# State-space phases rounded once for four heads in a tile without repeated rows

## The chip, the cores and the metric

One core of one Trainium2 chip runs the whole program. The metric is device time in microseconds of one execution. The kernel before took 1458.82 us, the median of 3 runs (1457.29 to 1459.02).

## What is computed

A two-layer decoder over x of 16 sequences, 56 steps and 256 channels. Layer 0 is a gated scan, a cross-attention and a mixture of experts. Layer 1 is a state-space layer with 64 heads (the part that the change touches), a latent cross-attention over 1500 context rows and a quantised feed-forward layer. The state-space layer, cut to what matters:

```python
dt = softplus(dt_raw + dt_bias)                       # 64 heads
a = exp(-exp(A_log) * dt)
Bh = rms(Braw) + B_bias ; Ch = rms(Craw) + C_bias     # 64 states, per head through the bias
phi = cumsum(dt, axis=1)[..., None] * rope_freqs      # 32 frequencies per head
Bh = rope(Bh, phi) ; Ch = rope(Ch, phi)               # v1*cos(phi) - v2*sin(phi), v1*sin(phi) + v2*cos(phi)
h = a_t * h + u_t B_t ;  y_t = h . C_t                # scan over 56 steps
```

The phase phi belongs to a head and one of its 32 frequencies; both halves of the 64 states (the even and the odd ones) use the same phase. It can be many turns long, so it is brought to a fraction of one turn before a sine is taken of it.

## The kernel before, in words

Everything runs from one program per engine, written out by hand with semaphores. The scan is replaced by a product of matrices per head: decay between any two steps, times B.C between these steps, times u. The heads go in 32 pairs (`NP2`); the partitions of a tile are the two heads of a pair times 64 states, its 896 columns (`BT`) are 16 sequences times 56 steps. Pairs are numbered 0 to 31; four pairs make one trip of a hardware loop (`SSM_TRIPS`, pairs 4 to 23), and the pairs before and after are written out.

For one pair `hp` the work is:

- SyncE, `ssm_load_time` (L370 to L378): two DMAs broadcast the cumulated time of each of the two heads from HBM (`t_scr`) to 64 partitions of `frac`, which has two slots. They wait until the sines of pair hp-2 have read the slot (`m_sin`).
- ScalarE, `ssm_turns` (L1281 to L1285): multiplies by the frequency in turns (`fcol`, 128 partitions).
- VectorE, `ssm_rotation` (L1606 to L1613): rounds into `turn` and subtracts, which leaves the fraction in `frac`.
- ScalarE, `ssm_sines` (L1287 to L1295): Abs (L1292), Sin (L1293) and cosine (L1294) into `cs` and `sn`. It waits for the fraction and for the products of pair hp-2 (`m_pr`), and then counts `m_sin` up.
- VectorE, `ssm_products` (L1615 to L1627): four scalar-tensor-tensor operations (L1624) and an addition (L1627) make the rotated B and C.
- TensorE, `ssm_mix` (L880): B.C into two banks of PSUM, which wait for the decay product of the pair before (`m_mt`).
- VectorE, `ssm_decay` (L1634): the product with the decays, which ScalarE has made by exponentials for four pairs at a time, in every fourth step (`ssm_decay_exp`, L1308).
- TensorE, `ssm_y` (L896); ScalarE copies y out for two pairs at a time (L1300); SyncE stores it (L403). SyncE also loads u (L397) and, every fourth step, the rows of the decays (L385, L387).

The order on each engine is the order of the code. In step k VectorE does products(k+1), decay(k), rotation(k+3); ScalarE does in even steps the copy of y, in step 4n+3 four exponentials, then turns(k+3) and sines(k+3); SyncE's issues stand in the order of `ssm_sync`: time of pair k+5, u of pair k+3, the decay rows in every fourth step, y in every second. SyncE waits in that order too, so an issue stands behind the waits of those ahead of it.

Of the kernel before, what the change touches and what calls it, by code (L numbers as in the profile page):

```python
# [18 lines left out]
P = 128  # L19
# [23 lines left out]

SSM_CONSTS = 15
SSM_UNITS = {0: (0, 1), 1: (2, 3), 24: (4, 5), 25: (6, 7), 28: (8, 9), 29: (10, 11), 30: (12, 13), 31: (14, 15)}
# [37 lines left out]
def decoder(nc, A, out):  # L83
    with ExitStack() as ctx:
# [32 lines left out]
        dconst = sb("dconst", [DK, P + NT])  # L117
        fcol = sb("fcol", [P, NP2])
        bias = sb("bias", [P, 4, NH // 2])
# [68 lines left out]
        dtt = sb("dtt", [P, PAIRS, NH], where=p4)  # L188
        turn = sb("turn", [P, BT], where=p4)
        frac = sb("frac", [P, 2, BT], where=p4)  # L190
        sn = sb("sn", [P, 2, BT], where=p4)
# [126 lines left out]
        m_pr, m_dd, m_dm, m_ex = (sem("ssm_" + n) for n in ("products", "decay_rows", "decay_mm", "decay_exp"))  # L318
        m_tbc = [sem(f"ssm_time_bcast_{n}") for n in range(2)]
        m_uh = [sem(f"ssm_u_loaded_{n}") for n in range(4)]  # L320
        m_ys = [sem(f"ssm_y_stored_{n}") for n in range(2)]
# [20 lines left out]
        def _(sp):  # L342
# [27 lines left out]

            def ssm_load_time(hp, slot):

                if not isinstance(hp, int) or hp >= 2:
                    sp.wait_ge(m_sin, hp - 1)
                for h2 in range(2):
                    h = 2 * hp + h2
                    src = t_scr[h:h + 1] if isinstance(hp, int) else t_scr[bass.ds(h, 1)]
                    sp.dma_start(frac[64 * h2:64 * h2 + 64, slot, :], src.broadcast_to((64, BT))).then_inc(m_tbc[slot], 16)  # L378

# [36 lines left out]
            ssm_load_time(0, 0)  # L416
            ssm_load_time(1, 1)
            sp.wait_ge(d_cum, 3)
# [7 lines left out]
            ssm_load_decay(0)  # L426
            for hp in (2, 3, 4):
                ssm_load_time(hp, hp % 2)
            for hp in range(4):
# [3 lines left out]
            with sp.Fori(0, SSM_TRIPS) as j:  # L433
                for d in range(4):
                    ssm_load_time(4 * j + (9 + d), (d + 1) % 2)
# [91 lines left out]
        def _(g):  # L527
# [639 lines left out]
        def _(act):  # L1167
# [112 lines left out]

            def ssm_turns(hp, slot, nth):  # L1281

                act.wait_ge(m_tbc[slot], 32 * nth)
                f = fcol[:, hp:hp + 1] if isinstance(hp, int) else fcol[:, bass.ds(hp, 1)]
                act.activation(frac[:, slot, :], frac[:, slot, :], ACT.Copy, scale=f).then_inc(m_tu, 1)  # L1285

            def ssm_sines(hp, slot):  # L1287

                act.wait_ge(m_fr, hp + 1)
                if not isinstance(hp, int) or hp >= 2:  # L1290
# [37 lines left out]
            ssm_std(3)  # L1328
            ssm_sines(0, 0)
            ssm_sines(1, 1)  # L1330
            ssm_scalar(-1)
            for k in range(4):
                ssm_scalar(k)
            with act.Fori(0, SSM_TRIPS) as j:
                own.enter(j, 8)
                for d in range(4):
                    if d % 2 == 0:
                        ssm_copy_y(2 * j + (1 + d // 2), (1 + d // 2) % 2, j + (1 + d // 2))
                    if d == 3:
                        for n in range(4):  # L1340
                            ssm_decay_exp(4 * j + (8 + n), n, False)
                    ssm_turns(4 * j + (7 + d), (d + 3) % 2, 2 * j + ((7 + d) // 2 + 1))
                    ssm_sines(4 * j + (7 + d), (d + 3) % 2)
            own.leave(SSM_TRIPS)
# [90 lines left out]
        def _(v):  # L1435
# [170 lines left out]

            def ssm_rotation(hp, slot):

                v.wait_ge(m_tu, hp + 1)
                if not isinstance(hp, int) or hp >= 1:  # L1610
                    v.wait_ge(m_fr, hp)
                own.step(v.tensor_scalar(turn[:], frac[:, slot, :], ROUND, -ROUND, ALU.add, ALU.add))
                v.tensor_tensor(frac[:, slot, :], frac[:, slot, :], turn[:], ALU.subtract).then_inc(m_fr, 1)  # L1613

# [35 lines left out]
            ssm_inputs_scaled(1)  # L1650
            ssm_vector(-3)
            ssm_inputs_scaled(2)
            ssm_norm(2)
            ssm_inputs_scaled(3)
            ssm_vector(-2)
            ssm_norm(3)
# [8 lines left out]
            with v.Fori(0, SSM_TRIPS) as j:  # L1665
                own.enter(j, 12)
                for d in range(4):
                    k = 4 * j + (4 + d)
                    ssm_products(k + 1, (d + 1) % 2)
                    ssm_decay(k, d % 2, d)  # L1670
                    ssm_rotation(k + 3, (d + 3) % 2)
            own.leave(SSM_TRIPS)
# [213 lines left out]
def layouts(inp):  # L1886
# [33 lines left out]
    L["Wmo"] = inp["L1_attn_W_out"]  # L1920
    L["fcol"] = np.tile(inp["L1_attn_rope_freqs"], (1, 2)).reshape(NH // 2, P).T
    bb, cb = inp["L1_attn_B_bias"], inp["L1_attn_C_bias"]
# [4 lines left out]
    L["nw"] = inp["L1_attn_norm_w"].reshape(DI // P, P).T  # L1927
    L["sgn"] = (np.where(np.arange(P) % DS < DS // 2, -1.0, 1.0) / (2 * np.pi)).astype(f).reshape(P, 1)
    row, when = np.arange(DK)[:, None], np.arange(NT)[None, :] % T
# [45 lines left out]
```

## Time and profile before

| | |
|---|---|
| median of 3 runs | 1458.82 us (1457.29 to 1459.02) |
| the profiled execution, its own time | 1458.15 us |
| its span | 1456.4 us |
| TensorE matmul busy | 1190.9 us, 82% of the span |
| VectorE busy | 1009.9 us, 69% |
| ScalarE busy | 567.5 us, 39% |
| GpSimd busy | 492.1 us, 34% |
| mean granted TensorE clock | 0.887 |

The profiled execution is 0.67 us below the median. An engine's share is over the whole program, whose stages have different limits: the state-space stage lies from about 300 to 650 us. In the groups of instructions the number after the bar is busy time and mean duration of one, then the idle time ahead of them with what ended it. An "x2" in a timeline is two instructions merged, and its time runs from the start of the first to the end of the last; neighbouring VectorE instructions overlap by some 0.08 us. "SPq" rows are SyncE's DMA issues: the time of the issuing, not of the transfer.

### The profile page before, as it was taken

The page shows a single profiled execution, that of the slowest core. Times are in us where ns is not written, and L with a number is a line of the kernel's source. Part 1 is how long each engine was busy: PE and PEld are TensorE (multiplying, and loading weights), DVE is VectorE, ACT ScalarE, POOL GpSimd, SP SyncE. Part 2 cuts the span into 40 slices and gives each one's busy share as a digit, 9 for nine tenths or more (in the row PEclk, how much of TensorE's full clock was granted, in tenths as well). Part 3 has the DMA queues.
Part 4 walks back from the last instruction along what each step waited for, and adds up shares of the span by engine and source line. Part 5 has one row for each costly group of instructions (what it writes and reads, how often), then busy time and mean ns, then how long its engine had stood idle before and what let it go on. Part 6 is the DMA issues. An engine that isn't in the chain of part 4 may idle for free.

```text
span 1456.4 us, 29553 instructions
## 1 busy us (share of the span) xinstructions
PE 1190.9 (82%) x11136; PEld 585.4 (40%) x11136; DVE 1009.9 (69%) x1353; ACT 567.5 (39%) x900; POOL 492.1 (34%) x326
## 2 busy tenths in 40 slices
PE   6777879886565567576999979999999999999981
PEld 3566435333454455442444423333333333333340
DVE  4665464568799999745566656777777777788348
ACT  3222221255666667621232224444444444444410
POOL 1000000400000000000655527777677777776500
PEclk9796899987767777788999969999999999999995
DMA  7000000022122222112111100000000000000000
GB/s 240 1 1 1 0 1 1 0 55 62 49 68 70 76 70 71 42 61 62 51 52 51 40 11 11 12 11 11 11 11 11 11 21 11 11 0 0 1 11 25
DMA packets 39053, 47.38 MB, mean 33 GB/s; under 512 B 14092, under 2 KB 29484, under 8 KB 38996
## 3 DMA queue, kind: packets, MB, share of 16 engines
q1 hardware_dynamic: 38740, 46.55, 11.4%
q8 instruction: 41, 0.67, 0.2%
q14 instruction: 16, 0.13, 0.0%
q10 hardware_dynamic: 256, 0.03, 0.0%
HBM read 40.72 MB, written 3.72 MB: 31 GB/s over the span
## 4 chain that ended last, share of the span: by engine, by line
PE 38%; DVE 19%; POOL 18%; issue 16%; ACT 7%; POOLq 1%; DVEq 0%; DMA 0%; ACTq 0%; SPq 0%
POOL psm L597 7%; POOL psm L600 4%; PE PS L983 4%; PE PS L992 3%; PE PS L1066 3%; DVE rotc L1624 2%; DVE rotb L1624 2%; PE PS L1088 2%; POOL kvr L587 2%; PE PS L764 2%; PE PS L1056 2%; PE PS L1003 2%; PE PS L768 2%; POOL kvr L588 2%; POOL kvp L582 1%
## 5 line engine op out<-in xcount | busy, mean ns | idle before, releaser
L1409 ACT ACTIVATE pe<-PS 125x448 f32<-125x448 f32 x384 | 202.4, 547 | 267.1 <-PE PS L1057 253.7
L1750 DVE TENSOR_REDUCE rmp<-PS 112x1 f32<-112x500 f32 x384 | 234.6, 671 | 56.5 <-PE PS L1043 56.5
L1066 PE MATMUL PS<-pe,kvr 125*64 125x448 f32 x768 | 187.1, 566 | 3.2 <-ACT pe L1409 3.2
L597 POOL TENSOR_TENSOR psm<-pe 125x896 f32<-125x896 f32 x64 | 134.9, 2108 | 121.6 <-ACT pe L1409 121.1
L880 PE MATMUL PS<-rotc,rotb 64*64 64x56 f32 x4096 | 100.5, 278 | 72.0 <-DVE sq L1634 67.5
L1056 PE MATMUL PS<-qb,khi 128*125 128x448 f16 x384 | 149.7, 390 | 2.2 <-DMA qb<-rmn 2.2
L600 POOL TENSOR_TENSOR psm<-psm,pe 125x896 f32<-125x896 f32 x64 | 133.0, 2077 | 41.2 <-ACT pe L1409 38.9
L1057 PE MATMUL PS<-qb,klo 65*125 65x448 f16 x384 | 136.7, 356 | 0.0
L566 POOL MEMSET pick<- 128x128 f32 x1 | 0.2, 208 | 388.2 <-DVE xT L1689 388.2
L880 PEld LDWEIGHTS PS<-rotc,rotb 64*64 64x64 f32 x4096 | 95.5, 191 | 86.2 <-issue 86.2
L1043 PE MATMUL PS<-khi,qb 64*112 64x500 f16 x384 | 112.1, 430 | 3.6 <-DVE qb L1742 3.2
L1703 DVE TENSOR_TENSOR cn<-PS,rqt 96x448 f32<-96x448 f32 x128 | 69.4, 611 | 57.6 <-PE PS L992 57.6
L1056 PEld LDWEIGHTS PS<-qb,khi 128*125 128x125 f16 x384 | 51.8, 135 | 111.7 <-ACT pe L1409 52.6
L617 POOL TENSOR_TENSOR cn<-cn 96x448 f32<-96x448 f32 x64 | 70.3, 1128 | 65.4 <-PE PS L1003 65.4
L1043 PEld LDWEIGHTS PS<-khi,qb 64*112 64x112 f16 x384 | 35.4, 126 | 128.1 <-DVE rmp L1750 87.8
L1771 DVE RECIPROCAL rden<-PS 128x448 f32<-128x448 f32 x16 | 47.3, 2957 | 39.2 <-PE PS L1083 39.2
L1066 PEld LDWEIGHTS PS<-pe,kvr 125*64 125x64 f32 x768 | 38.1, 135 | 74.5 <-ACT pe L1409 42.0
L1292 ACT ACTIVATE cs<-frac 128x896 f32<-128x896 f32 x32 | 30.4, 951 | 71.2 <-DVE frac L1613 71.2
L1729 DVE TENSOR_TENSOR klo<-PS,khi 64x500 f16<-64x500 f32 x48 | 31.8, 670 | 37.2 <-ACT khi L1390 36.9
L1057 PEld LDWEIGHTS PS<-qb,klo 65*125 65x125 f16 x384 | 52.8, 137 | 8.6 <-issue 3.6
L983 PE MATMUL PS<-xn,lwq 128*128 128x448 f32 x128 | 54.4, 569 | 0.0
L556 POOL MEMSET dtc<- 64x1024 f32 x1 | 0.9, 944 | 151.3 <-DVE xT L1565 151.3
(297 smaller groups left out, 2099.2 us busy)
## 6 DMA issues: line engine op xcount, KB each, us to landing
frac<-time_scratch SPq DMA_DIRECT2D x64, 224.0 KB, 3.6
kvx<-in_ctx_dram SPq DMA_DIRECT2D x16, 375.0 KB
uh<-ua SPq DMA_DIRECT2D x32, 64.0 KB, 3.3
lwq<-in_Lwq_dram SPq DMA_DIRECT2D x16, 128.0 KB, 2.1
lwo<-in_Lwo_dram SPq DMA_DIRECT2D x16, 128.0 KB, 2.1
y_scratch<-yo SPq DMA_DIRECT2D x64, 28.0 KB
yT<-y_scratch SPq DMA_DIRECT2D x4, 448.0 KB, 4.8
lwc<-in_Lwc_dram SPq DMA_DIRECT2D x16, 96.0 KB, 2.0
```

The lines of the kernel that those rows point to most:

```text
L597: g.tensor_tensor(psm[:, k % 2, :, :], tiles[0], tiles[1], ALU.add).then_inc(c_pa, 1)
L600: g.tensor_tensor(psm[:, k % 2, :, :], psm[:, k % 2, :, :], tiles[2], ALU.add).then_inc(c_pa, 1)
L617: ins = g.tensor_tensor(rot[:, hf, r, :], rp4[:, hf, 2 * r, :], rp4[:, hf, 2 * r + 1, :], ALU.add)
L880: mm = pe.matmul(PS[64 * b2:64 * b2 + 64, h2, i * T:(i + 1) * T], rotb[rows, slot, n, b * T:b * T + TP], rotc[rows, slot, 0, b * T:(b + 1) ...
L983: mm = pe.matmul(bank(hf), lwq[:, slot, c, :], xn[:, c, hf::2, 0:T], start=c == 0, stop=c == KC - 1)
L1043: pe.matmul(PS[0:2 * T, j, 0:S // 3], (qb2, qb3)[n % 2][rows, slot, 2 * T * k:2 * T * (k + 1)], khi[rows, slot, j * (S // 3):(j + 1) * (S ...
L1056: pe.matmul(PS[0:KP, 3 + n % 3, 0:NT], khi[:, slot, keys], qb1[:, slot, cut], start=True, stop=False)
L1057: pe.matmul(PS[0:KP, 3 + n % 3, 0:NT], klo[:, slot, keys], qb2[:, slot, cut], start=False, stop=True).then_inc(c_sm, 1)
L1066: mm = pe.matmul(PS[DC * hf:DC * hf + DC, 6, 0:NT], kvr[:, slot, j, DC:2 * DC], pe3[:, (2 * j + hf) % 6, :], start=j == 0, stop=j == KT - 1)
L1409: act.activation(pe3[:, n % 6, :], PS[0:KP, 3 + n % 3, 0:NT], ACT.Exp).then_inc(c_ex, 1)
L1703: ins = v.tensor_tensor(cols(rp4[:, hf, n, :]), bank(2 + 2 * hf + r, rows=slice(0, RQ)), rqt[:, k:k + 1, :].broadcast_to((RQ, HB, T)), ALU ...
L1750: v.tensor_reduce(rmp[:, n:n + 1], PS[0:2 * T, n % 3, 0:S // 3], AX, ALU.max).then_inc(c_mr, 1)
```

## The change

The time is now spread over a tile `quart` for four heads: 4 heads times 32 frequencies fill 128 partitions with no row repeated (before, each phase stood twice, once for each half of the states). `quart` takes the place of the first half of `yT`, which is unused until the stage's end, and has two slots. The frequency product and the rounding are done there, once for two pairs. Then four DMAs, from SBUF to SBUF, 32 partitions each, spread the fraction of a pair to the four quarters of `frac`. What was folded into the frequency (the sign and 1/2pi) moves: 1/2pi is multiplied in once on GpSimd (`TURN`), and the sign goes into the bias and into the normalised B and C. The core of the diff:

```diff
-        fcol = sb("fcol", [P, NP2])
+        fcol = sb("fcol", [P, NP2 // 2])
+        quart = yT[:, 0:2, :]
+        m_du = [sem(f"ssm_frac_spread_{n}") for n in range(2)]
@@ SyncE
-            def ssm_load_time(hp, slot):
-                if not isinstance(hp, int) or hp >= 2:
-                    sp.wait_ge(m_sin, hp - 1)
-                for h2 in range(2):
-                    h = 2 * hp + h2
-                    src = t_scr[h:h + 1] if isinstance(hp, int) else t_scr[bass.ds(h, 1)]
-                    sp.dma_start(frac[64 * h2:64 * h2 + 64, slot, :], src.broadcast_to((64, BT))).then_inc(m_tbc[slot], 16)
+            def ssm_load_time(q, slot, nth):
+                if not isinstance(q, int) or q >= 2:
+                    sp.wait_ge(m_du[1], nth)
+                    sp.sem_inc(s_gate, 1)
+                for r in range(4):
+                    h = 4 * q + r
+                    src = t_scr[h:h + 1] if isinstance(q, int) else t_scr[bass.ds(h, 1)]
+                    sp.dma_start(quart[32 * r:32 * r + 32, slot, :], src.broadcast_to((32, BT))).then_inc(m_tbc[slot], 16)
+            def ssm_spread(hp, slot, quad):
+                sp.wait_ge(m_fr, quad + 1)
+                sp.sem_inc(s_gate, 1)
+                if not isinstance(hp, int) or hp >= 2:
+                    sp.wait_ge(m_sin, hp - 1)
+                for h2 in range(2):
+                    rows = slice(64 * (slot % 2) + 32 * h2, 64 * (slot % 2) + 32 * h2 + 32)
+                    for part in range(2):
+                        at = 64 * h2 + 32 * part
+                        sp.dma_start(frac[at:at + 32, slot % 2, :], quart[rows, slot // 2, :]).then_inc(m_du[slot % 2], 16)
             def ssm_sync(k, d):
-                if not isinstance(k, int) or k + 5 < NP2:
-                    ssm_load_time(k + 5, (d + 1) % 2)
+                if 0 <= k + 5 < NP2:
+                    ssm_spread(k + 5, (d + 5) % 4, (k + 5) // 2)
+                if d % 2 == 1 and k + 7 < NP2:
+                    ssm_load_time((k + 7) // 2, (k + 7) // 2 % 2, 64 * ((k + 7) // 2 - 1))
@@ ScalarE
-                if k + 3 < NP2:
-                    ssm_turns(k + 3, (k + 3) % 2, (k + 3) // 2 + 1)
-                    ssm_sines(k + 3, (k + 3) % 2)
+                if k % 2 == 0 and k + 6 < NP2:
+                    ssm_turns((k + 6) // 2, (k + 6) // 2 % 2, (k + 6) // 4 + 1)
+                if 0 <= k + 3 < NP2:
+                    ssm_sines(k + 3, (k + 3) % 2, (k + 3) // 2 + 1)
@@ ssm_sines
-                act.wait_ge(m_fr, hp + 1)
+                act.wait_ge(m_du[slot], 64 * nth)
@@ VectorE
-                if k + 3 < NP2:
-                    ssm_rotation(k + 3, (k + 3) % 2)
+                if k % 2 == 1 and k + 5 < NP2:
+                    ssm_rotation((k + 5) // 2, (k + 5) // 2 % 2)
@@ GpSimd, once
-            g.tensor_scalar(fcol[:], fcol[:], sgn[:], None, ALU.mult).then_inc(s_c4, 1)
+            g.tensor_scalar(bias[:, 1::2, :], bias[:, 1::2, :], sgn[:], None, ALU.mult).then_inc(s_c4, 1)
+            g.tensor_scalar(fcol[:], fcol[:], TURN, None, ALU.mult).then_inc(s_c4, 1)
@@ ssm_norm, VectorE, four times
-                for s in range(2):
-                    ins = v.tensor_tensor(bcn[:, 2 * x + s, hf * NT:(hf + 1) * NT], PS[:, bb + s, 0:NT], bst[x], ALU.mult)
-                ins.then_inc(b_n, 1)
+                v.tensor_tensor(bcn[:, 2 * x, hf * NT:(hf + 1) * NT], PS[:, bb, 0:NT], bst[x], ALU.mult)
+                v.scalar_tensor_tensor(bcn[:, 2 * x + 1, hf * NT:(hf + 1) * NT], PS[:, bb + 1, 0:NT], sgn[:], bst[x],
+                                       ALU.mult, ALU.mult).then_inc(b_n, 1)
```

The written-out start follows the same pattern: times of quads 0 and 1 at once, the spread of pair 0 behind the first decay rows, then steps -4 to -1 of `ssm_sync`, and only then the loads of u for pairs 0 to 3.

**How instructions move.** VectorE, steps 0 and 1 (decay of pair 0 to the fraction behind the decay of pair 1), before:

```order
L1634 TENSOR_TENSOR sq<-PS,dec 128x896 [waits ssm_g,ssm_decay_exp]
L1612 TENSOR_SCALAR turn<-frac 128x896 [waits ssm_frac,ssm_turns]
L1613 TENSOR_TENSOR frac<-frac,turn 128x896 [waits vector_own]
L1624 SCALAR_TENSOR_TENSOR rotc<-bcn,bias,cs 128x896 [waits ssm_g,ssm_sin]
L1624 SCALAR_TENSOR_TENSOR rotc<-bcn,bias,sn 128x896
L1624 SCALAR_TENSOR_TENSOR rotb<-bcn,bias,cs 128x896
L1624 SCALAR_TENSOR_TENSOR rotb<-bcn,bias,sn 128x896
L1627 TENSOR_TENSOR rotc<-rotc 128x896 [waits vector_own]
L1634 TENSOR_TENSOR sq<-PS,dec 128x896 [waits ssm_g,ssm_decay_exp]
```

and now, in the numbering of the changed file (L1639 and L1640 are the rounding and the subtraction, L1651 and L1654 the products, L1661 the decay product; `quart` shows as `yT`):

```order
L1661 TENSOR_TENSOR sq<-PS,dec 128x896 [waits ssm_g,ssm_decay_exp]
L1651 SCALAR_TENSOR_TENSOR rotc<-bcn,bias,cs 128x896 [waits ssm_g,ssm_sin]
L1651 SCALAR_TENSOR_TENSOR rotc<-bcn,bias,sn 128x896
L1651 SCALAR_TENSOR_TENSOR rotb<-bcn,bias,cs 128x896
L1651 SCALAR_TENSOR_TENSOR rotb<-bcn,bias,sn 128x896
L1654 TENSOR_TENSOR rotc<-rotc 128x896 [waits vector_own]
L1661 TENSOR_TENSOR sq<-PS,dec 128x896 [waits ssm_g,ssm_decay_exp]
L1639 TENSOR_SCALAR turn<-yT 128x896 [waits ssm_frac,ssm_turns]
L1640 TENSOR_TENSOR yT<-yT,turn 128x896 [waits vector_own]
```

The rounding behind the decay of pair 0 is gone; the one behind the decay of pair 1 is for two pairs.

SyncE in the loop, second step of a trip (L378 is the broadcast of time), before:

```order
L378 ISA [waits ssm_sin]
L378 DMA frac<-time_scratch 64x896
L378 ISA
L378 DMA frac<-time_scratch 64x896
L395 REGISTER_ALU
L397 ISA [waits ssm_y]
L397 DMA uh<-ua 128x128
```

and now (L394 the spread, L382 the broadcast of time to `quart`):

```order
L389 REGISTER_ALU [waits ssm_frac]
L394 DMA frac<-yT 32x896 [waits ssm_sin]
L394 DMA frac<-yT 32x896 x3
L377 ISA
L382 ISA [waits ssm_frac_spread_1]
L382 DMA yT<-time_scratch 32x896
L382 ISA
L382 DMA yT<-time_scratch 32x896
L382 ISA
L382 DMA yT<-time_scratch 32x896
L382 ISA
L382 DMA yT<-time_scratch 32x896
```

The two broadcasts have become four spreads, which wait for the fraction and the sines, and behind them four broadcasts, which wait for an earlier spread to land.

ScalarE in the loop, third step (L1300 or L1326 copies y, L1285 or L1311 is the product with the frequency, then Abs, Sin and cosine), before:

```order
L1300 COPY yo<-PS 128x2x8x56 [waits ssm_y_stored_0]
L1285 ISA [waits ssm_time_bcast_1]
L1285 ACTIVATE frac<-frac,fcol 128x896
L1289 REGISTER_ALU
L1292 ACTIVATE cs<-frac 128x896 [waits ssm_products,ssm_frac]
L76 REGISTER_ALU
L1293 ACTIVATE sn<-frac 128x896 [waits scalar_own]
L1294 ACTIVATE cs<-cs,cst 128x896
```

and now:

```order
L1311 ISA [waits ssm_time_bcast_0]
L1311 ACTIVATE yT<-yT,fcol 128x896
L1317 REGISTER_ALU [waits ssm_frac_spread_1]
L1318 ACTIVATE cs<-frac 128x896 [waits ssm_products]
L77 REGISTER_ALU
L1319 ACTIVATE sn<-frac 128x896 [waits scalar_own]
L1320 ACTIVATE cs<-cs,cst 128x896
```

The frequency product stands in every second step only; it still waits for the time to land, and Abs behind it waits for the spread (`ssm_frac_spread`) instead of VectorE's fraction.

## Rows read from the trace of the kernel before

**Rows 1.** Windows of the state-space stage: us, then busy (x instructions), clock, DMA

```profile
353.19:394.58 41.39, 22.45 (x784) 16.81 (x784) 32.15 (x34) 25.31 (x29) 0.00 (x0) 0.77 0.24 62
394.58:570.78 176.20, 106.76 (x3888) 90.07 (x3888) 160.41 (x162) 115.16 (x122) 0.00 (x0) 0.73 0.28 69
489.54:524.78 35.24, 21.34 (x776) 18.38 (x776) 32.07 (x33) 23.02 (x26) 0.00 (x0) 0.68 0.27 68
570.78:640.39 69.61, 46.94 (x1456) 33.19 (x1456) 48.62 (x49) 36.97 (x44) 0.00 (x0) 0.85 0.18 44
```

**Rows 2.** Groups by line, 300 to 650 us: busy us, mean ns | idle before

```profile
L1613 DVE TENSOR_TENSOR frac<-frac,turn 128x896 f32<-128x896 f32 x32 | 35.0, 1093 | 1.1
...
L1285 ACT ACTIVATE frac<-frac,fcol 128x896 f32<-128x896 f32 x32 | 33.3, 1041 | 3.4 <-DMA frac<-time_scratch 1.9 <-ACT cs L1294 1.4
...
L1612 DVE TENSOR_SCALAR turn<-frac 128x896 f32<-128x896 f32 x32 | 19.9, 621 | 24.0 <-ACT frac L1285 23.9
```

**Rows 3.** Timeline, 479 to 500 us: start, us, engine, instruction [idle before]

```profile
484.28 0.95 ACT L1292 ACTIVATE cs<-frac 128x896 f32<-128x896 f32 x1 [3.04 <-DVE frac L1613]
...
486.12 1.03 ACT L1294 ACTIVATE cs<-cs,cst 128x896 f32<-128x896 f32 x1
...
487.38 1.13 SPq L378 DMA_DIRECT2D frac<-time_scratch  x2
...
490.56 1.73 ACT L1308 ACTIVATE dec<-PS 128x896 f32<-128x896 f32 x2 [0.21 <-PE PS L912]
...
492.18 1.03 ACT L1285 ACTIVATE frac<-frac,fcol 128x896 f32<-128x896 f32 x1
493.25 0.63 DVE L1612 TENSOR_SCALAR turn<-frac 128x896 f32<-128x896 f32 x1 [2.62 <-ACT frac L1285]
...
495.04 0.95 ACT L1292 ACTIVATE cs<-frac 128x896 f32<-128x896 f32 x1 [1.82 <-DVE frac L1613]
...
498.15 1.03 ACT L1294 ACTIVATE cs<-cs,cst 128x896 f32<-128x896 f32 x1
```

**Rows 4.** Timeline of SyncE's DMA issues, 465 to 535 us

```profile
471.39 1.15 SPq L378 DMA_DIRECT2D frac<-time_scratch  x2
472.76 0.52 SPq L397 DMA_DIRECT2D uh<-ua  x1
473.57 0.35 SPq L385 DMA_DIRECT2D lhd<-cum_rows_scratch  x1
474.10 0.30 SPq L387 DMA_DIRECT2D rhd<-cum_cols_scratch  x1
474.69 1.71 SPq L403 DMA_DIRECT2D y_scratch<-yo  x4
```

**Rows 5.** SyncE's timeline: issues with fixed addresses, 303 to 470 and 1441 to 1446 us

```profile
323.04 0.33 SPq L387 DMA_DIRECT2D rhd<-cum_cols_scratch  x1
...
353.29 2.53 SPq L397 DMA_DIRECT2D uh<-ua  x4
...
1441.67 3.35 SPq L485 DMA_DIRECT2D out_dram<-y  x8
```

**Rows 6.** Tile yo: its DMA issues, duration ns min/median/max

```profile
L403 SPq DMA_DIRECT2D y_scratch<-yo x64: 275/287/497, 377.2 to 640.0; - x64
```

**Rows 7.** Tile frac: its DMA issues and their landing

```profile
L378 SPq DMA_DIRECT2D frac<-time_scratch x64: 465/486/1619, 303.6 to 593.2; - x64
...
DMA to landing us min/median/max: 3.2/3.6/5.0
```

**Rows 8.** Tile lwq, copies of 128 KB from HBM: landing

```profile
DMA to landing us min/median/max: 1.9/2.1/3.8
```

**Rows 9.** Timeline at both ends of the stage, 364 to 400 and 592 to 645 us

```profile
376.83 0.92 ACT L1308 ACTIVATE dec<-PS 128x896 f32<-128x896 f32 x1
...
387.53 0.63 DVE L1612 TENSOR_SCALAR turn<-frac 128x896 f32<-128x896 f32 x1 [3.97 <-ACT frac L1285]
...
604.92 0.63 DVE L1612 TENSOR_SCALAR turn<-frac 128x896 f32<-128x896 f32 x1 [4.11 <-ACT frac L1285]
```

More of the change, by code:

```diff
@@ L42 @@
 PIECES = 3 * LH // 2
-SSM_CONSTS = 15
+SSM_CONSTS = 16
+TURN = 0.15915494309189535
 SSM_UNITS = {0: (0, 1), 1: (2, 3), 24: (4, 5), 25: (6, 7), 28: (8, 9), 29: (10, 11), 30: (12, 13), 31: (14, 15)}
@@ L405, in ssm_sync @@
             def ssm_sync(k, d):
-                if not isinstance(k, int) or k + 5 < NP2:
-                    ssm_load_time(k + 5, (d + 1) % 2)
+                if 0 <= k + 5 < NP2:
+                    ssm_spread(k + 5, (d + 5) % 4, (k + 5) // 2)
+                if d % 2 == 1 and k + 7 < NP2:
+                    ssm_load_time((k + 7) // 2, (k + 7) // 2 % 2, 64 * ((k + 7) // 2 - 1))
+                if k < 0:
+                    return
                 if not isinstance(k, int) or 4 <= k + 3 < NP2:
@@ L415, in _ @@
             sp.wait_ge(d_ts, 16)
-            ssm_load_time(0, 0)
-            ssm_load_time(1, 1)
+            ssm_load_time(0, 0, None)
+            ssm_load_time(1, 1, None)
             sp.wait_ge(d_cum, 3)
@@ L426, in _ @@
             ssm_load_decay(0)
-            for hp in (2, 3, 4):
-                ssm_load_time(hp, hp % 2)
+            for k in range(-5, 0):
+                if k == -5:
+                    ssm_spread(0, 0, 0)
+                else:
+                    ssm_sync(k, k % 4)
             for hp in range(4):
@@ L434, in _ @@
                 for d in range(4):
-                    ssm_load_time(4 * j + (9 + d), (d + 1) % 2)
+                    ssm_spread(4 * j + (9 + d), (d + 1) % 4, 2 * j + (9 + d) // 2)
+                    if d % 2 == 1:
+                        ssm_load_time(2 * j + (11 + d) // 2, (11 + d) // 2 % 2, 128 * j + 64 * ((11 + d) // 2 - 1))
                     ssm_load_u(4 * j + (7 + d), (d + 3) % 4)
@@ L1279, in _, with ssm_turns, ssm_sines @@
             act.copy(cum3[:, 1, :, 0:T], acum.rearrange("p (b t) -> p b t", t=T)).then_inc(d_c2, 1)
[L1281 to L1287, printed above, removed]
-                act.wait_ge(m_fr, hp + 1)
+            def ssm_turns(q, slot, nth):
+                act.wait_ge(m_tbc[slot], 64 * nth)
+                f = fcol[:, q:q + 1] if isinstance(q, int) else fcol[:, bass.ds(q, 1)]
+                act.activation(quart[:, slot, :], quart[:, slot, :], ACT.Copy, scale=f).then_inc(m_tu, 1)
+            def ssm_sines(hp, slot, nth):
+                act.wait_ge(m_du[slot], 64 * nth)
                 if not isinstance(hp, int) or hp >= 2:
@@ L1328, in _ @@
             ssm_std(3)
-            ssm_sines(0, 0)
-            ssm_sines(1, 1)
-            ssm_scalar(-1)
+            for k in range(-3, 0):
+                ssm_scalar(k)
             for k in range(4):
@@ L1341, in _ @@
                             ssm_decay_exp(4 * j + (8 + n), n, False)
-                    ssm_turns(4 * j + (7 + d), (d + 3) % 2, 2 * j + ((7 + d) // 2 + 1))
-                    ssm_sines(4 * j + (7 + d), (d + 3) % 2)
+                    if d % 2 == 0:
+                        ssm_turns(2 * j + (10 + d) // 2, (10 + d) // 2 % 2, j + ((10 + d) // 4 + 1))
+                    ssm_sines(4 * j + (7 + d), (d + 3) % 2, 2 * j + ((7 + d) // 2 + 1))
             own.leave(SSM_TRIPS)
@@ L1605, in ssm_inputs_scaled, with ssm_rotation @@
                                 ALU.mult).then_inc(z_u, 1)
[L1607 to L1613, printed above, removed]
+            def ssm_rotation(q, slot):
+                v.wait_ge(m_tu, q + 1)
+                if not isinstance(q, int) or q >= 1:
+                    v.wait_ge(m_fr, q)
+                own.step(v.tensor_scalar(turn[:], quart[:, slot, :], ROUND, -ROUND, ALU.add, ALU.add))
+                v.tensor_tensor(quart[:, slot, :], quart[:, slot, :], turn[:], ALU.subtract).then_inc(m_fr, 1)
             def ssm_products(hp, slot):
@@ L1650, in _ @@
             ssm_inputs_scaled(1)
-            ssm_vector(-3)
+            ssm_vector(-5)
             ssm_inputs_scaled(2)
@@ L1654, in _ @@
             ssm_inputs_scaled(3)
-            ssm_vector(-2)
+            ssm_vector(-3)
             ssm_norm(3)
@@ L1665, in _ @@
             with v.Fori(0, SSM_TRIPS) as j:
-                own.enter(j, 12)
+                own.enter(j, 10)
                 for d in range(4):
@@ L1670, in _ @@
                     ssm_decay(k, d % 2, d)
-                    ssm_rotation(k + 3, (d + 3) % 2)
+                    if d % 2 == 1:
+                        ssm_rotation(2 * j + (9 + d) // 2, (9 + d) // 2 % 2)
             own.leave(SSM_TRIPS)
@@ L1920, in layouts @@
     L["Wmo"] = inp["L1_attn_W_out"]
-    L["fcol"] = np.tile(inp["L1_attn_rope_freqs"], (1, 2)).reshape(NH // 2, P).T
+    L["fcol"] = inp["L1_attn_rope_freqs"].reshape(NH // 4, P).T
     bb, cb = inp["L1_attn_B_bias"], inp["L1_attn_C_bias"]
@@ L1927, in layouts @@
     L["nw"] = inp["L1_attn_norm_w"].reshape(DI // P, P).T
-    L["sgn"] = (np.where(np.arange(P) % DS < DS // 2, -1.0, 1.0) / (2 * np.pi)).astype(f).reshape(P, 1)
+    L["sgn"] = np.where(np.arange(P) % DS < DS // 2, -1.0, 1.0).astype(f).reshape(P, 1)
     row, when = np.arange(DK)[:, None], np.arange(NT)[None, :] % T
```

## Prediction

> **What bounds the kernel now.** The share of each engine over the whole program says little, because the change touches one stage. I first read the windows [rows 1]. From the first decay product (353.19) to the last load of y (640.39) the stage takes 287 us. The five trips of the loop, pairs 4 to 23, take 176.2 us, which is 35.24 us for four pairs or 8.81 us for a pair. In such a trip VectorE is busy for 32.07 us and ScalarE for 23.0, so VectorE is the bound, with 3.17 us of idle time in a trip. Second, the groups by line [rows 2]: 32 roundings of 0.62 us and 32 subtractions of 1.09 us; with the overlap of 0.08 one pair's rounding costs 1.63 us. Third, the timeline [rows 3] shows where the idle time comes from: once in a trip the rounding waits 2.62 us for the frequency product, which stands on ScalarE behind four exponentials (492.18 behind 490.56). Fourth, SyncE: its broadcast of the time starts 0.23 us after the cosine ends (486.12 + 1.03 = 487.15, the issue at 487.38), because `frac` has two slots and `m_sin` frees them [rows 3]. SyncE is thus already tied to ScalarE's sines, but one pair's two issues are short (1.15 us) and land long before they are used.
>
> **What VectorE gains.** Of four roundings in a trip two go: 2 x 1.63 = 3.3 us. The fraction that VectorE waited 2.62 us for is now asked for two steps later, so the idle time could go too. VectorE's own floor becomes 32.07 - 3.3 = 28.8 us for a trip, and ScalarE sheds two products of 1.04 us [rows 2]. If nothing else were late, five trips would save 5 x (35.24 - 28.8) = 32 us. The other instructions that change (one of two normalising products in four calls, GpSimd's two small products once in place of one) I cost at nothing: same sizes, or done before anyone waits for them.
>
> **What the change adds: issues in a queue that waits.** In a trip SyncE issued 8 broadcasts, 4 loads of u, 2 of decay rows and 8 stores of y, 22 in all. Now it issues 16 spreads and 8 broadcasts of 32 partitions beside the same 14, so 38. The order matters more. The spread of pair k+5 waits for the sines of pair k+3 to free the slot, and the broadcast of the next quad's time stands behind it in the queue. The frequency product of that quad is the next thing that ScalarE does after the sines (in the next step), and every later sine stands behind this product. So there is a ring: sines of pair k+3, four spreads, four broadcasts, landing, frequency product, sines of pair k+4, sines of pair k+5, and round again, once for two pairs. Before there was no such ring, as a broadcast was wanted two steps after the sines that freed its slot.
>
> Prices of the ring's links:
> - An issue with a fixed address, 32 partitions (the spread). Four of 128 partitions took 2.53 us, 0.63 each; eight of 56 partitions 3.35 us, 0.42 each [rows 5]; the shortest issue of 8 partitions lasts 0.28 [rows 6]. I take 0.42, the nearest row in partitions, with 0.28 and 0.63 as bounds: four make 1.68.
> - An issue with an address from a register (the broadcast to `quart`). The pitch is 1.15 - 0.49 = 0.66 at 64 partitions [rows 4, 7] and (1.71 - 0.29) / 3 = 0.47 at 8 partitions [rows 4, 6]. I take 0.56, between the two; the last of four is issued 1.68 after the first.
> - Landing after the last issue. The old broadcast with 224 KB takes 3.2 to 3.6 us, mostly [rows 7]; a load of 128 KB from HBM takes 2.1 [rows 8]. A new one has 112 KB, from the same repeated row of HBM: I take 3.0, nearer to the same kind of copy, bounds 2.1 and 3.6.
> - Frequency product and sines: 1.04 [rows 2] and 487.15 - 484.28 = 2.87 [rows 3], so 3.91. Four exponentials with their table load: 492.29 - 487.15 = 5.14; the sines behind them, with a table load of their own: 499.18 - 495.04 = 4.14 [rows 3].
> - SyncE's other work of an even step: u 0.74 (472.54 to 473.28), decay rows 1.12 (to 474.40), four stores 2.00 (to 476.40); a wait that is already met costs about 0.22 [rows 4].
>
> A trip goes round the ring twice. **Half A** (no exponentials): product and sines 3.91, reaction 0.23, spreads 1.68, then u 0.74, decay rows 1.12 and stores 2.00, spreads of the next pair 1.68, broadcasts 1.68, landing 3.0, two waits 0.44: 16.5 us. Here SyncE is the link, as its even step ends at 9.7 and the second pair's sines already at about 6.8. **Half B**: 3.91, then exponentials 5.14 and sines 4.14 (SyncE's even step is hidden under them), reaction 0.23, spreads 1.68, broadcasts 1.68, landing 3.0, a wait 0.22: 20.0 us. Together 36.5 us against 35.24 now: +1.2 for a trip, **+6 us** for five. VectorE, at 28.8, then waits for the sines, and its saving is idle time.
>
> The Trainium skill has a rule against this place in the sum ("DMA: Bandwidth & Descriptors", on issuing engines that are not separate queues): the time a sequencer takes to initiate a DMA is usually small beside the DMA. The rows show 1.15 us of issuing beside a landing of 3.6 [rows 4, 7], so here the trace does not bear it out for eight issues in a row. With issues at nothing, 5.0 us of half A and 3.4 of half B go, and VectorE's floor of 28.8 would decide; that case is priced among the rivals.
>
> **The start.** ScalarE now meets the ring before it is hidden by anything. The first spread is issued behind the decay rows at 323.4 [rows 5]. From there: spread and landing 4.5, sines with a table 4.1, then spreads, broadcasts (static) and landing 6.4, product and sines 3.9, four exponentials about 7 (each waits for TensorE, an estimate), sines 4.1, again 6.4 and 3.9, two SiLUs with a table 2.3, sines 4.1, again 6.4, product and sines with table 5.2, a table load 1.3: the exponential of pair 4 starts at 383.0 where it was 376.83 [rows 9]. The 3.97 us that VectorE waited there for a frequency product go in part. I take **+5 us**, between +2 and +9. The loads of u, four issues behind all this, come late for `ssm_y` of pair 0 but within the same delay.
>
> **The end.** The last broadcast is issued in step 23, the last product in step 24. From there the ring is gone, and what stood behind the exponentials at 604 (product 1.04 and rounding 1.63, the 4.11 of idle time [rows 9]) leaves the chain, then once more for pair 31. TensorE's projections take over part of it. I take **-4 us**, between -6 and -1.
>
> **Sum.** +6 + 5 - 4 = +7 us. The profiled execution took 1458.15, which is 0.67 below the median of 1458.82; so 1465.2 by its own clock and about **1466 us** beside the median.
>
> **Bounds.** All low (0.28, 0.47, 2.1): halves of 14.2 and 18.3, 32.5 for a trip, -14 for five, with the two ends about 1445. All high (0.63, 0.66, 3.6): 19.1 and 21.7, +28, with the ends (each pass is 2 us longer) about 1491.
>
> **Rivals.**
> 1. *The issues are cheap and the landing short, so the ring is shorter than a trip is now* (the other side). It decides where halves A and B together fall under 35.24, and their place is SyncE's eight issues between sines and product. For: fewer partitions for an issue, half the bytes, the spread reads SBUF. Against: the 0.42 for 56 partitions [rows 5]. At 0.35, 0.50 and 2.4 the halves are 15.1 and 19.0, -6 for the loop, and 1452 in all, down to 1445.
> 2. *VectorE's floor decides*, and nothing of the ring shows: 28.8 us for a trip, -32 there and -4 at the end, some 1423. It needs both halves together under 28.8, and even all lower bounds give 32.5. It is the case of the skill's rule above.
> 3. *No change*: with the landing of rows 8, 2.1, and issues as taken, the trip is 36.5 - 1.8 = 34.7, -3 for the loop, and the ends give +1 back; the time stays within 3 us of 1458.8. The Trainium skill's fit ("SBUF — State Buffer", the DMA setup-cost knee), 2 us and bytes over 436 GB/s, gives 2.3 us for 112 KB and so speaks for this case; its estimate for the old 224 KB, 2.5, is under the 3.2 to 3.6 that the trace has [rows 7].
> 4. *Issues as dear as those of 64 and 128 partitions* (0.63 and 0.66): 36.5 grows by 12 x 0.21 + 6 x 0.10 = 3.1, +15 more for the loop, and more at the start: 1483.
>
> **Chances.** My forecast (1462 to 1477) 0.45, rival 4 0.17, rival 3 0.14, rival 1 0.20, rival 2 0.04. Under 0.2% of the time, 2.9 us, a measurement of this kernel can't tell from no change. Faster by more: 0.24; within: 0.14; slower by more: 0.62. The range leaves out rival 2 and the outer ends of rivals 1 and 4: 1448 to 1488.
>
> **What the profile would show.** If right: VectorE has 16 roundings, and waits for the cosine (L1320 of the changed file) in most pairs; ScalarE's frequency product (L1311) is idle for several us ahead of each, waiting for the DMA from `time_scratch`; SyncE's broadcasts start right behind the spreads; two successive products in a trip lie about 16.5 and 20 us apart; the pair's period is near 9.1 us. If the product doesn't wait for its DMA, the ring isn't the bound and rival 1 or 2 holds. If the issues are 0.6 us apart, rival 4. If VectorE waits for TensorE instead, I have misjudged the mix behind the exponentials.

## The result, and the profile after

The changed kernel takes **1468.72 us** (median of 4 runs, 1468.22 to 1469.76) against 1458.92 for the kernel before in the same session: a ratio of 1.0072, 95% interval 1.0057 to 1.0086, or 9.8 us more. The forecast was 1466. The profiled run of the changed kernel took 1468.68, with a span of 1466.9.

First the stretches of the stage. The windows of the changed kernel: one trip of the loop, the five trips from the decay product of pair 4 to that of pair 24, and from there to the first product on the loaded y (columns as in [rows 1]):

```profile
489.19:526.44 37.25, 20.08 (x776) 16.59 (x776) 29.45 (x30) 20.91 (x22) 0.00 (x0) 0.68 0.37 90
395.12:583.20 188.08, 99.32 (x3865) 81.11 (x3855) 146.02 (x142) 104.24 (x110) 0.00 (x0) 0.71 0.37 89
583.20:654.28 71.08, 49.09 (x1528) 32.72 (x1516) 42.39 (x40) 34.98 (x42) 0.00 (x0) 0.86 0.25 60
```

VectorE has in fact 14.4 us less to do in the five trips (146.0 instead of 160.4 [rows 1]), and the trips take 11.9 us more. Its idle time went from 15.8 to 42.1 us. The last stretch took 73.1 before (from 570.78, with the first product on y at 643.89).

What ends the waits in the five trips (the waits of the changed kernel, 395.12 to 583.20: engine, line, releaser, us in total, times, longest), first the longest of all, then those of VectorE alone:

```profile
ACT yT L1311 <- DMA yT<-time_scratch: 75.7, 10, 11.0
```

```profile
DVE turn L1639 <- ACT yT L1311: 16.3, 10, 2.8
DVE rotc L1651 <- ACTq L1321: 13.5, 14, 1.2
DVE sq L1661 <- PE PS L906: 11.2, 6, 2.5
```

ScalarE's frequency product, L1311, waits all ten times for the broadcast time to land, 7.6 us each. VectorE's 41.0 us lie behind that in three shares: the fraction, the cosine (L1321 is the increment behind it), and TensorE's product of the rotated B and C, L906. Half B shows the third: L906 starts at 504.98, behind the decay rows' product L938, which had waited until 503.31 for an exponential that stands on ScalarE behind the frequency product. A list of VectorE's waits alone names three causes; that they are one is shown by the first experiment, where all three go.

One turn of both halves is in the timeline of the changed kernel (ScalarE and SyncE):

```profile
479.94 1.04 ACT L1311 ACTIVATE yT<-yT,fcol 128x896 f32<-128x896 f32 x1 [5.49 <-DMA yT<-time_scratch]
...
482.71 1.03 ACT L1320 ACTIVATE cs<-cs,cst 128x896 f32<-128x896 f32 x1
483.81 2.43 SPq L394 DMA_DIRECT2D frac<-yT  x4
...
488.36 1.72 SPq L419 DMA_DIRECT2D y_scratch<-yo  x4
490.33 2.44 SPq L394 DMA_DIRECT2D frac<-yT  x4
...
493.13 1.90 SPq L382 DMA_DIRECT2D yT<-time_scratch  x4
...
497.00 1.04 ACT L1311 ACTIVATE yT<-yT,fcol 128x896 f32<-128x896 f32 x1 [8.95 <-DMA yT<-time_scratch]
...
509.01 1.03 ACT L1320 ACTIVATE cs<-cs,cst 128x896 f32<-128x896 f32 x1
510.11 2.44 SPq L394 DMA_DIRECT2D frac<-yT  x4
...
512.90 1.90 SPq L382 DMA_DIRECT2D yT<-time_scratch  x4
...
516.91 1.04 ACT L1311 ACTIVATE yT<-yT,fcol 128x896 f32<-128x896 f32 x1 [5.45 <-DMA yT<-time_scratch]
```

Read it as a ring. Half A, 479.94 to 497.00: product and sines to 483.74, spreads, u, decay rows, stores, spreads, broadcasts, landing. Half B, 497.00 to 516.91: product and sines, the exponentials, sines with their table to 510.04, spreads 0.07 later, broadcasts, landing. The last broadcast of half A ends at 496.87, 0.13 us ahead of the next product (from the chain that ended last, 465 to 515: start, us):

```profile
494.72 2.15 DMA yT<-time_scratch
```

Two prices could only be read from the changed kernel: those of its new copies. The first is in its tile `frac` (issues of the spread, ns min/median/max, then landing in us):

```profile
L394 SPq DMA_DIRECT2D frac<-yT x128: 507/590/1192, 321.4 to 612.7; - x128
...
DMA to landing us min/median/max: 2.2/2.3/2.9
```

The second is in its tile `yT`, the place of `quart`:

```profile
L382 SPq DMA_DIRECT2D yT<-time_scratch x64: 315/343/1577, 301.6 to 589.8; - x64
...
DMA to landing us min/median/max: 2.1/2.3/5.7
```

Four spreads from 490.33 with the last from 492.18 (the chain of waits lists them one by one) are 0.62 apart, four broadcasts 0.53.

### The profile page after: what moved, and what is told of

It is laid out like the page before. It is cut to its first block, busy times and chain, and to the rows that moved or that the text cites. A ratio compares the mean times of both kernels' runs of the same rounds, so it can differ in the third digit from the quotient of the medians.

```text
span 1466.9 us, 29694 instructions
## 1 busy us (share of the span) xinstructions
PE 1185.1 (81%) x11136; PEld 576.0 (39%) x11136; DVE 987.9 (67%) x1321; ACT 551.0 (38%) x884; POOL 492.6 (34%) x327
## 4 chain that ended last, share of the span: by engine, by line
PE 37%; POOL 18%; issue 16%; DVE 11%; ACT 8%; SPq 6%; DMA 3%; POOLq 1%; ACTq 0%; DVEq 0%
POOL psm L623 7%; POOL psm L626 4%; PE PS L1009 4%; PE PS L1018 3%; SPq L394 3%; PE PS L1092 3%; DMA yT<-time_scratch 2%; PE PS L1114 2%; PE PS L790 2%; POOL kvr L613 2%; PE PS L1082 2%; PE PS L1029 2%; PE PS L794 2%; POOL kvr L614 2%; ACT cs L1320 2%
## 5 line engine op out<-in xcount | busy, mean ns | idle before, releaser
L906 PE MATMUL PS<-rotc,rotb 64*64 64x56 f32 x4096 | 92.6, 264 | 22.0 <-DVE sq L1661 20.0
L906 PEld LDWEIGHTS PS<-rotc,rotb 64*64 64x64 f32 x4096 | 87.7, 178 | 39.2 <-issue 39.2
L938 PE MATMUL PS<-rhd,lhd 94*128 94x448 bf16 x64 | 25.6, 524 | 89.4 <-ACT dec L1334 45.5
L1661 DVE TENSOR_TENSOR sq<-PS,dec 128x896 f32<-128x896 f32 x32 | 34.8, 1086 | 39.6 <-PE PS L906 39.6
L1757 DVE TENSOR_TENSOR klo<-PS,khi 64x500 f16<-64x500 f32 x48 | 31.9, 670 | 37.3 <-ACT khi L1417 37.0
```

Of the source, the lines that this page charges most:

```text
L906: mm = pe.matmul(PS[64 * b2:64 * b2 + 64, h2, i * T:(i + 1) * T], rotb[rows, slot, n, b * T:b * T + TP], rotc[rows, slot, 0, b * T:(b + 1) ...
```

## The experiments

The first four ran against 1459.06 for the kernel before (13 runs), the second four against 1457.64 (13 runs). The cuts of code leave out the counts of semaphores that change along. "A trip" is the time between decay products four pairs apart, in the loop; the stage ends with the first product on the loaded y (643.89 before, 654.28 in the change).

**Broadcasts ahead of the spreads.** The time of the next quad needs only older spreads to have landed; it stands behind the newest ones by its place in the queue alone. In odd steps it goes first:

```diff
 ssm_load_time:
+                    sp.wait_ge(m_du[0], nth)
                     sp.wait_ge(m_du[1], nth)
 ssm_sync, and the same in the loop:
-                if 0 <= k + 5 < NP2:
-                    ssm_spread(k + 5, (d + 5) % 4, (k + 5) // 2)
                 if d % 2 == 1 and k + 7 < NP2:
                     ssm_load_time((k + 7) // 2, (k + 7) // 2 % 2, 64 * ((k + 7) // 2 - 1))
+                if 0 <= k + 5 < NP2:
+                    ssm_spread(k + 5, (d + 5) % 4, (k + 5) // 2)
```

> The kernel after the change with one thing moved: in SyncE's odd steps the four broadcasts of the next quad's time are issued ahead of the four spreads (with waits that the two earlier spreads of that slot have landed), not behind them. The DMAs are the same in number, size and kind. Theory A (the ring: the spread waits for the sines, the broadcast stands behind it, the frequency product waits for its landing, all later sines for the product): the product no longer waits, both halves of a trip fall out of the ring, and VectorE's own work of about 28.8 us decides a trip in place of 37.3. The loop gives back about 40 us and the ends some more: 1415 to 1435. Theory B (the 16 more issues in a trip and their traffic cost by themselves, wherever they stand): the time stays within 3 us of 1468.7.

Measured: **1405.21 us**, ratio 0.9637 (0.962 to 0.9654). The same instructions in another order are 63.5 us faster than the change, and 54 us faster than the kernel before. Its windows from pair 4 to 24 and from there to y:

```profile
382.99:527.99 145.00, 94.82 (x3881) 80.26 (x3882) 143.48 (x141) 103.74 (x111) 0.00 (x0) 0.78 0.47 113
527.99:591.03 63.04, 45.77 (x1464) 31.42 (x1464) 42.04 (x42) 34.16 (x41) 0.00 (x0) 0.93 0.28 66
```

A trip is 29.0 us and VectorE is busy for 28.7 of it. Its 41.0 us of listed waits in the five trips of the change have shrunk to one of 0.3:

```profile
DVE rotc L1652 <- ACTq L1322: 0.3, 1, 0.3
```

The timeline shows why (SyncE and ScalarE of this kernel, lines shifted by one):

```profile
482.85 1.90 SPq L383 DMA_DIRECT2D yT<-time_scratch  x4
...
484.94 2.44 SPq L395 DMA_DIRECT2D frac<-yT  x4
...
486.93 1.04 ACT L1312 ACTIVATE yT<-yT,fcol 128x896 f32<-128x896 f32 x1 [2.67 <-DMA yT<-time_scratch]
```

The product still waits 2.7 us in this half, but nobody waits for it. So the order in the queue, not the number of issues or the bytes, made the change slower: the DMA engines are busier here (a share of 0.47 in the five trips) than in the change (0.37) or before (0.28 [rows 1]). The size was missed: theory A allowed 1415 at best. The five trips gave 31.2 us against before, as expected of VectorE's floor; nearly all the rest came at the ends. The first four pairs took 32.1 instead of 41.4, of which 3.5 are VectorE's work and the rest its waits. The last stretch took 63.0 instead of 73.1: only one rounding is left there where five were, 6.6 us of work, and 3.5 of waiting went too.

**Half of the roundings left out of the kernel before**, with its old DMAs. The kernel leaves out the rounding and the subtraction of every odd pair and gives these pairs a fixed frequency factor, so their phases are wrong:

```diff
 ssm_rotation:
+                if slot == 1:
+                    v.sem_inc(m_fr, 1)
+                    return
 ssm_turns:
-                ... scale=f)
+                ... scale=1e-4 if slot == 1 else f)
```

> The kernel before the change with the rounding and the subtraction of every odd pair left out and its frequency factor set to 1e-4 (so the phases of odd pairs are wrong), no DMA changed. It prices what the change meant to save, alone. Theory: VectorE bounds this stage, so a trip loses two roundings of 1.63 us, 35.2 to about 31.9; the wait of 2.6 us behind the exponentials stays, since that rounding is an even pair's. Loop -17, ends -3: about 1439. Rival (VectorE's saving is idle time in the kernel before as well, because ScalarE or TensorE are as late): within 3 us of 1458.9.

Measured: **1427.25 us**, ratio 0.979 (0.9773 to 0.9807), 12 us below the 1439 expected. The five trips:

```profile
389.24:546.56 157.32, 95.62 (x3888) 82.00 (x3888) 144.03 (x141) 114.37 (x122) 0.00 (x0) 0.78 0.30 78
```

A trip is 31.5 us (31.9 expected). VectorE's work counts in full: 16.4 us less of it made the five trips 18.9 us shorter. Of the 30.7 us that the stage is shorter, 5.3 lie before these trips and 6.5 behind them; the ends were what the estimate had too small. Doing the frequency product once for two pairs, two steps ahead, as the broadcast-first kernel does, is the other difference between the two kernels, and fits the 2.5 us a trip between 31.5 and 29.0: here VectorE waits 9.9 us in the five trips for the product, there for none.

**Eight spreads for a pair**, each of half the columns:

```diff
-                        sp.dma_start(frac[at:at + 32, slot % 2, :], quart[rows, slot // 2, :]).then_inc(m_du[slot % 2], 16)
+                        for col in range(2):
+                            cut = slice(NT * col, NT * col + NT)
+                            sp.dma_start(frac[at:at + 32, slot % 2, cut], quart[rows, slot // 2, cut]).then_inc(m_du[slot % 2], 16)
```

> The kernel after the change with each spread cut into two DMAs of 448 columns: eight issues for a pair in place of four, the same bytes. Theory A (ring, in which an issue costs its pitch of 0.63 us): three times four issues more in a trip's ring, 12 x 0.63 = +7.6 us for a trip, +38 for the loop and a few more at the start: 1505 to 1515. If the pitch goes by bytes, not by the issue: nearly no change. Theory B (landing and traffic decide): nearly no change.

Measured: **1524.07 us**, ratio 1.0455 (1.0435 to 1.0475), 9 us over the upper end of what was expected. The five trips:

```profile
409.15:636.69 227.54, 99.91 (x3837) 82.00 (x3840) 146.21 (x142) 102.93 (x109) 0.00 (x0) 0.68 0.29 74
```

They take 45.5 us each where they took 37.6 in the change, 7.9 more (twelve issues of 0.63 are 7.6), and the decay product of pair 4 comes another 14 us later. I had put this too low: the start too goes round the ring. The issues of half the bytes last as long as the whole ones did (tile `frac` of this kernel):

```profile
L396 SPq DMA_DIRECT2D frac<-yT x256: 507/591/1808, 322.8 to 672.8; - x128
...
DMA to landing us min/median/max: 1.9/2.0/3.7
```

**Two spreads for a pair**, of 64 rows. Half of the rows get the fraction of the wrong head, so the output is not the reference's; the instructions and their sizes are otherwise those of the change:

```diff
-                for h2 in range(2):
-                    rows = slice(64 * (slot % 2) + 32 * h2, 64 * (slot % 2) + 32 * h2 + 32)
-                    for part in range(2):
-                        at = 64 * h2 + 32 * part
-                        sp.dma_start(frac[at:at + 32, ...
+                rows = slice(64 * (slot % 2), 64 * (slot % 2) + 64)
+                for part in range(2):
+                    sp.dma_start(frac[64 * part:64 * part + 64, ...
```

> The kernel after the change with two spreads of 64 partitions for a pair in place of four of 32 (each half of the tile gets the rows of both heads, so the phases of half of the rows belong to the wrong head); the same bytes. Theory A with a pitch of 0.63 us for an issue whatever its partitions: 6 issues fewer in a trip's ring, -3.8 us for a trip, -19 for the loop: 1446 to 1451. If the pitch goes by partitions: within 3 us of 1468.7.

Measured: **1456.76 us**, ratio 0.999 (0.9978 to 1.0003): 12 us faster than the change, short of the 18 to 23 expected. SyncE's timeline of this kernel:

```profile
482.56 1.12 SPq L393 DMA_DIRECT2D frac<-yT  x2
484.04 2.32 SPq L382 DMA_DIRECT2D yT<-time_scratch  x4
```

and the landing of its spreads:

```profile
DMA to landing us min/median/max: 2.7/3.4/4.7
```

Two spreads take 1.12 instead of 2.44, but two things are given back. The four broadcasts behind them take 2.32 instead of 1.90. A spread of 64 rows lands after 3.4 us instead of 2.3, and the broadcasts, the same as in the change, land after 3.1 instead of 2.3 (from tile `yT` of this kernel):

```profile
DMA to landing us min/median/max: 2.2/3.1/5.8
```

That the longer landing of the spreads ahead holds the broadcasts up is likely, but not shown. For half A that is -2 x 1.3 + 0.4 + 0.8 = -1.4, for half B -1.3 + 0.4 + 0.8 = -0.1; the products lie 15.5 to 15.9 and 19.4 to 19.6 apart, where they lay 17.1 to 17.3 and 19.9 to 20.0; some 0.3 us of half B is left open. I had counted the issues and taken the landing as fixed.

**Two spreads with the ring open**: the same edit in the broadcast-first kernel, with the same wrong rows.

> The kernel with the broadcasts ahead of the spreads (1405.21 us), and in it the same edit as in the run of two spreads: two spreads of 64 rows for a pair in place of four of 32 (half of the rows come from the wrong head, so the output isn't the reference's). Behind the ring, in the changed kernel, this edit gave 12.0 us. Theory A, the issues cost only because they stand in the ring between the sines and the frequency product: with the ring open their number is free, 1405 plus or minus 4 us, a trip of four pairs at 29.0 us as before. Theory B, issuing costs wherever SyncE does it: again some 8 to 12 us less, 1393 to 1397. A third outcome, over 1409, would say that the longer landing of the bigger spreads (3.4 us instead of 2.3) now reaches the sines.

Measured: **1401.61 us**, ratio 0.9615 (0.9591 to 0.964), which overlaps that of the broadcast-first kernel. Its five trips:

```profile
381.05:525.14 144.09, 92.02 (x3888) 77.79 (x3888) 143.07 (x141) 105.95 (x113) 0.00 (x0) 0.82 0.51 118
```

By the traces the five trips are 0.9 us shorter (144.1, or 28.8 a trip, with VectorE busy for 28.6 and no wait listed), where inside the ring the edit gave 11.6. In the loop neither eight issues less in a trip nor a landing of 3.4 us (the median of this kernel's spreads too) matters once nothing goes round through them. That speaks for theory A; the 3 us that are left lie mostly at the ends, where the decay product of pair 4 comes 1.9 us earlier and the last stretch is 1.7 us shorter.

**Stores of y at the end of the odd step**, a test of what the forecast said of half A:

```diff
-                    if d % 2 == 0:
+                    if d % 2 == 1:
                         ssm_store_y(2 * j + (1 + d // 2), (1 + d // 2) % 2)
```

and likewise in the written-out steps.

> The changed kernel with the four stores of y moved from the even step of SyncE to the end of the odd step, behind the broadcasts, where SyncE otherwise waits for the frequency product and the sines. Everything else as it is. The prediction said that SyncE is the link in half A (u, decay rows and the stores stand between two groups of spreads) and that in half B its even step is hidden under the exponentials. Theory A, that is so: half A is shorter by the 2.0 us of the stores (17.2 to 15.2), half B stays at 19.9, the trip is 35.2 instead of 37.25, and the time about 1468.7 - 5 x 2.0 = 1458, with the written-out pairs perhaps 1455. Theory B, half A is held by ScalarE's sines or by TensorE: no change, 1466 to 1471.

Measured: **1462.45 us**, ratio 1.0039 (1.0026 to 1.0053), above the 1455 to 1458 expected of theory A and below the 1466 to 1471 of theory B. The five trips, and the frequency products in ScalarE's timeline of this kernel:

```profile
396.36:575.57 179.21, 101.98 (x3836) 84.02 (x3840) 145.55 (x141) 103.28 (x110) 0.00 (x0) 0.71 0.39 94
```

```profile
477.56 1.04 ACT L1311 ACTIVATE yT<-yT,fcol 128x896 f32<-128x896 f32 x1 [5.75 <-DMA yT<-time_scratch]
...
492.83 1.04 ACT L1311 ACTIVATE yT<-yT,fcol 128x896 f32<-128x896 f32 x1 [7.16 <-DMA yT<-time_scratch]
...
512.96 1.04 ACT L1311 ACTIVATE yT<-yT,fcol 128x896 f32<-128x896 f32 x1 [5.68 <-DMA yT<-time_scratch]
```

Half A is 15.3 us (15.2 expected, 17.1 to 17.3 before the move), half B 20.1: SyncE is the link in A, and in B its even step is hidden. The five trips gave 8.9 us (10 expected) and the stage 8.0, of which the medians of the two kernels show 6 and their ratios 5. What follows the stage, which no edit here touches, took 815.4 in this profiled run and 812.6 in the change's (812.5 to 816.1 over the profiled runs of all ten kernels), so a total alone can't tell 3 us here; the stretches of the stage can.

**Each rounding done twice**, in the change and in the broadcast-first kernel, 26 us of VectorE's work more in each:

```diff
+                for again in range(2):
                     own.step(v.tensor_scalar(turn[:], quart[:, slot, :], ROUND, -ROUND, ALU.add, ALU.add))
+                    if again == 0:
+                        own.step(v.tensor_tensor(quart[:, slot, :], quart[:, slot, :], turn[:], ALU.subtract))
```

> The changed kernel with each of the 16 roundings done twice (a rounding and a subtraction more on VectorE, 1.63 us, on the fraction that is already there; the result is the same). Theory A, the ring sets the time and VectorE has idle time of about 8 us in a trip: 16 x 1.63 = 26 us of work more cost nothing, 1466 to 1472 us, the trip stays at 37.25, unless the rounding comes late for the spread, which has a whole step of slack. Theory B, VectorE's work still counts for some part: 1475 to 1495.

> The kernel with the broadcasts ahead of the spreads (1405.21 us) with each of its 16 roundings done twice: 26 us more work on VectorE, as in the run before it. Theory A, with the ring open VectorE is the bound: each trip of four pairs is longer by 2 x 1.63 = 3.3 us (29.0 to 32.3), seven to eight such trips give 23 to 26 us, 1428 to 1432. Theory B, something else (TensorE, or SyncE) has taken over as the bound: under 1415.

Measured: **1471.52 us** in the change, ratio 1.0092 (1.0065 to 1.0119), which holds the change's 1.0072; **1429.84 us** with the ring open, ratio 0.9816 (0.9791 to 0.9842), 24.6 us over the kernel that it was made from. The five trips of the first:

```profile
396.74:583.86 187.12, 101.41 (x3828) 83.36 (x3832) 162.10 (x161) 102.46 (x108) 0.00 (x0) 0.68 0.37 89
```

and of the second:

```profile
387.29:549.28 161.99, 95.26 (x3888) 81.99 (x3888) 160.28 (x161) 106.06 (x111) 0.00 (x0) 0.77 0.44 106
```

16 us more of VectorE's work in five trips cost nothing in the change (188.1 to 187.1), where the whole stage ends 1.3 us later, and 17.0 us in the other (145.0 to 162.0), where it ends 21.4 later. VectorE's work was thus worth next to nothing inside the ring, and its full size with the ring open.

## Why the forecast came out as it did

The range held the result and the ring was the right mechanism, but all three terms of the sum were off, and their errors in part cancelled.

**The ring** was there, link by link, in the order forecast: the product waits for `time_scratch`, the broadcasts start right behind the spreads, 16 roundings are left, SyncE is the link in half A. The first experiment opens the ring and the whole loss goes. VectorE waits for the cosine in 14 of 20 pairs, as forecast, but that is only 13.5 of its 41.0 us; a sign that the forecast named against itself, waits for TensorE, is there too. They are 11.2 us in the five trips, 13.5 in the four pairs before them and 17.4 behind them. Before the change they were 0, 4.6 and 10.4, and with the ring open they are 0, 3.2 and 10.1: what came on top came with the ring.

**Issues and landing** were mis-sized, and in part cancelled. The spread was put at 0.42, from the issue of 56 partitions [rows 5]; it is 0.62 to 0.63, at the upper bound. Twelve stand in the ring in a trip: +2.5 us. The landing was put at 3.0 and is 2.3: twice in a trip, -1.4. The broadcast, at 0.56, is 0.53. Reactions and met waits make up the rest. Half A is 17.1 to 17.3 instead of 16.5, half B 19.9 to 20.0 as forecast, a trip 37.25 instead of 36.5. That is +2.0 a trip against before where +1.2 was forecast. Choosing the row nearest in partitions was the wrong choice: the kernels with spreads of 32 rows, of half of each row and of 64 rows have medians of 0.59, 0.59 and 0.56 for an issue, so between these sizes neither rows nor bytes set it. The pitch of the four loads of u, 0.63 [rows 5], from SBUF to SBUF too, was the right row; the 56 partitions went from SBUF to HBM.

**Loop, start, end.** Forecast +6, +5 and -4. Measured, between the same decay products: five trips +11.9, of which 10.2 are the steady 2.0 a trip and 1.7 belong to the first of them (38.97 us), still under the start. Start: the exponential of pair 4 comes at 381.37, 4.5 us late where 6 was worked out, but the decay product of pair 4 only 0.5 late, since the 3.97 us of waiting there [rows 9] are gone. Even with the 1.7 of the first trip the start cost 2.2 where 5 was forecast. The end gave 2.0 of the 4 forecast. One thing there was in no term: in the last round of the ring TensorE waits for ScalarE, which has waited 6.6 us for the time to land, and then runs slower (TensorE's timeline of the changed kernel, 583.20 to 654.28):

```profile
598.06 6.11 PE L866 MATMUL PS<-xn,wzx 128*128 128x448 f32 x8 [6.77 <-ACT siz L1294]
```

After 6.8 us of idle time these eight products take 6.11 us at a granted clock of 0.52, near the lower of TensorE's two levels (1.2 GHz). Eight such products take 3.25 us at 1.00 (2.4 GHz) before the change, after 1.5 us idle, and 3.24 with the ring open, after 1.2. Together the stage is +10.4 instead of +7. The loop's term was half of what it measured, and the start's far too high: that 1466 came within 3 us of 1468.72 is in part luck.

**Rival 2**, VectorE's floor, was priced at 1423 and is the state that the broadcast-first kernel reaches at 1405. Its loop term (-32) was right (-31.2); what I gave the ends (-4) was not: the stage ends 52.9 us earlier (591.03). Four of five roundings go at the end, not one product and rounding, and the waits for the fraction and for TensorE shrink at the start (9.0 us to 3.2). As a forecast of this change it fell: the eight issues stand in the way. The Trainium skill ("DMA: Bandwidth & Descriptors", on issuing engines that are not separate queues) calls the time to initiate a DMA usually small beside the DMA. For one DMA the trace agrees, 0.59 us beside a landing of 2.3, and it did for the two issues of 1.15 us beside a landing of 3.6 that the forecast held against the rule. Eight in a row take 4.7 us (490.33 to 495.03), about twice that landing, and what makes them harmless is the order.

**Rivals 3, 1 and 4.** Each had one price right. The landing, 2.3, lay between those of rival 3 (2.1) and rival 1 (2.4), the spread's issue was that of rival 4 (0.63). The forecast's sign of rival 4, issues 0.6 us apart, thus came, and its 1483 did not, as the landing and the start took it back. A dear issue and a short landing together come out close to the forecast, whose two errors have opposite signs. The Trainium skill's fit ("SBUF — State Buffer", the DMA setup-cost knee) gives an estimate of 2.3 us for 112 KB, and both new copies show 2.3. For the 224 KB of a spread of 64 rows its estimate is 2.5, and the trace has 3.4.

## What to carry to other kernels

Before adding DMAs to a queue whose engine waits on semaphores, follow the queue round: if a transfer that an engine needs stands behind issues that wait for that same engine, all of it, issues, landing and reaction, becomes a period. Ask of each transfer whether its own data and its own free slot require its place; here swapping two calls was worth 63 us. A saving on the busiest engine is worth its full size only while no such period is longer than that engine's work; doing the work twice tells in one run which of the two holds.

## What was not expected of the hardware

An issue of a spread, with a fixed address between two tiles of SBUF, lasts about 0.6 us in all three sizes tried (0.59 for 32 rows of 896 and of 448 columns, 0.56 for 64 rows of 896). Behind two spreads of 64 rows the issues of the four broadcasts are longer (2.32 to 2.34 us instead of 1.90), and those broadcasts land 0.8 us later, though nothing in them changed; no run shows why. What sets the pitch of an issue stays open: no run here varied the queue or the issuing engine.
